# The start of a two-layer graph kernel, and the place of VectorE's node work within a step

## The chip, the cores and the metric

One core of a Trainium2 chip runs the whole program. The metric is the device time of one execution in microseconds (us). It is told as the median of runs of the same program without the profiler; one further execution was profiled, and the rows below are from that one.

## What is computed

Two message-passing layers over 6250 nodes and 206250 edges that are sorted by their destination `dst`. A node row has 160 values: 64 scalars and 32 vectors of three parts. Each layer maps every node row by a small weight matrix, gathers the mapped row of each edge's source, multiplies it by edge weights from a two-stage network, sums over the edges of a destination, and then mixes, adds and normalizes per node. Cut to what matters:

```python
def layer0(x, a, es, sh, src, dst, ...):       # es: 16 edge scalars, sh: 4 edge values, a: one value a node
    w = silu(es @ Wfc1/4) @ Wfc2/8             # 192 edge weights
    f0, f1 = x0 @ Wl1_0 * a/8, x1 . Wl1_1 * a/sqrt(32)
    e0, e1 = f0[src], f1[src]                  # gather
    mid0, mid1 = w0*e0*sh0, w3*dot(e1, sh1)/sqrt(3)
    mid2, mid3 = w1*e0*sh1, w2*e1*sh0
    n* = segment_sum(mid*, dst) / max(count(dst), 1)
    alpha = scal @ Wa * a/sqrt(96)
    return self_map(x)*a + alpha * (scal @ Wl2_s, vec . Wl2_v) * a/sqrt(96)
x = layernorm(x + layer0(...))
x = layernorm(x + layer1(...))                 # the same shape: relu, 10 edge inputs, no count, no alpha
```

## The kernel before, in words

**Chunks and steps.** The edges are cut into C = 403 chunks of 512 (four tiles of 128). Each layer is a run of steps, one for each chunk, and every engine goes through the same steps with its own instruction list: `over_steps` (L248) writes out the first 40, loops over bodies of eight, and writes out the rest. The nodes are cut into NT = 49 tiles of 128. A tile's sums are complete about every eighth step, and its node work is spread over the following steps by the offsets of L78 to L80 (`STAGE`, `CONV`, `GATE`, `MIX`, `ROOT`, ...), counted from `base[n]`.

**Engines in a step c.** SyncE (SP) issues the loads of chunk c. GpSimd (POOL) issues four indirect gathers of 128 rows each (L486), into a ring of four chunks. TensorE (PE) does `fc1` of c, `fc2` of c-1, pieces of node work, and `sum_edges` of c-2, which first waits for `acc_added` of c-4. ScalarE (ACT) applies the nonlinearity and copies node data. VectorE (DVE) does, in this order: `resid`, `norm` and `mix_in` of a tile that is due; `add_sums(c-3)` (L818 to L826, the window sums from PSUM into `acc`); `stats_in`; `gate_first`; `windows(c)`, which writes the 24-column one-hot (L781), waits for the gathered rows, and makes `sh_vec` (L766), the spread one-hot (L760) and `sh_dot` (L771); `aggregate`; `gate_second`; the products of the first half (L798, L802, L806); `gate_third`; the products of the second half; `gate_last`; `invert_std`. Each engine does its list strictly in order, and a piece that depends on another of the same engine waits on a semaphore.

**Start.** ACT loads the first table weights `nodew[0]` (L527), DVE scales them (L680, L682), and TensorE maps the 49 node tiles in 13 quads (L1094, L1095); ACT (L545) and DVE (L703, `table_pairs`) multiply pairs of tiles by `a` into `rows`, SP loads the quads into three slots (L341) and stores them to `table0` (L348). POOL makes three index patterns (L474 to L476), issues the loads of `dst`, `first` and of the second layer's weights (L478 to L482), and zeroes `acc`, 25096 columns (L483). DVE converts `dst`, and counts the edges that lie outside their window (L723 to L734), between the table pairs; TensorE adds the counts over partitions (L1100), and only if any lies outside does a general path run at the end. The gathers of layer 0 wait for all of `table0`.

**Between the layers.** The gathers of layer 1 wait for all of `table1`, whose last tile is stored by SP at step `base+17` (L399), behind the four edge loads of layer 1 (twelve DMAs).

## Time and profile before

| | us |
|---|---|
| median of 3 runs (4182.41 to 4185.05) | 4183.54 |
| the profiled execution, whole | 4190.84 |
| its span, first to last instruction | 4189.0 |

```profile
PE 3710.4 (89%) x24040; PEld 3016.8 (72%) x24040; DVE 3467.6 (83%) x12532; ACT 670.2 (16%) x1319; POOL 3115.1 (74%) x3250
PEclk9999999999999999999989999999999999999998
```

The first line is each engine's busy time, its share of the span and its instructions (PEld is TensorE's weight loading). The second is the clock that TensorE was granted, in 40 equal slices of the span and in tenths of full speed. No engine is busy all the time, and the busy shares alone don't say which one sets the pace.

### The profile page before, as it was taken

Reading aid. Unit: us, or ns where it says so; the run is one execution under the profiler, and the core shown is the slowest. Engines: PE = TensorE matmul, PEld = TensorE weight load, DVE = VectorE, ACT = ScalarE, POOL = GpSimd, SP = SyncE. Lnnn points to the kernel's source line nnn. Section 1 sums busy time; section 2 is a strip of 40 time slices with the busy share of each in tenths; the row PEclk is TensorE's granted clock in tenths of the full one; section 3 lists DMA queues with packets and bytes.
Section 4 is the critical chain, followed back from the end, with each engine's and each line's share of the span. In section 5 each row is a group of like instructions: output and inputs, shape, how many; then the busy total and the mean of one; then the engine's idle time right before and its main releaser. Section 6 shows DMA issues by size and latency. Waiting matters only on the chain.

```text
span 4189.0 us, 99099 instructions
## 1 busy us (share of the span) xinstructions
PE 3710.4 (89%) x24040; PEld 3016.8 (72%) x24040; DVE 3467.6 (83%) x12532; ACT 670.2 (16%) x1319; POOL 3115.1 (74%) x3250
## 2 busy tenths in 40 slices
PE   6888898988989999898978888988888898889888
PEld 5676676766767777676767777777777777777776
DVE  5888888888888888888868888888888888888887
ACT  1011111111121111111111111111111111111111
POOL 4777777777777777777757777777777777777776
PEclk9999999999999999999989999999999999999998
DMA  4333333333333333333322333333333333333322
GB/s 118 75 81 83 82 82 82 82 83 82 82 82 82 82 82 83 82 81 81 82 65 73 76 74 76 75 76 76 74 76 76 76 76 75 76 77 74 76 74 67
DMA packets 471037, 330.12 MB, mean 79 GB/s; under 512 B 300929, under 2 KB 412864, under 8 KB 470972
## 3 DMA queue, kind: packets, MB, share of 16 engines
q0 software_dynamic: 155488, 265.53, 24.5%
q1 hardware_dynamic: 314188, 63.60, 7.6%
q8 instruction: 27, 0.44, 0.0%
q10 hardware_dynamic: 1296, 0.24, 0.0%
q14 instruction: 38, 0.31, 0.0%
HBM read 312.94 MB, written 16.06 MB: 79 GB/s over the span
## 4 chain that ended last, share of the span: by engine, by line
POOL 24%; issue 15%; DVE 5%; DMA 3%; PE 3%; DVEq 1%; POOLq 0%; SPq 0%; ACT 0%; ACTq 0%
POOL rows L486 24%; DMA rows<-table,src 3%; DVE sh_dot L771 1%; PE bank L1140 1%; DVE hot L760 1%; DVE prod L802 1%; DVE prod L798 1%; DVEq L832 1%; PE bank L1122 1%; PE bank L1105 1%; DVE prod L806 1%; PE bank L1142 1%; DVE sh_vec L766 0%; DVE acc L826 0%; DVE acc L819 0%
## 5 line engine op out<-in xcount | busy, mean ns | idle before, releaser
L486 POOL DMA_INDIRECT rows<-table,src x3224 | 3083.4, 956 | 1054.3 <-issue 924.5
L1140 PE MATMUL bank<-hot,prod 128*128 128x96 f32 x6448 | 1414.8, 302 | 429.3 <-DVE acc L826 386.8
L1140 PEld LDWEIGHTS bank<-hot,prod 128*128 128x128 f32 x6448 | 1028.1, 198 | 653.4 <-issue 429.4
L1142 PE MATMUL bank<-hot,prod 128*128 128x48 f32 x6448 | 1154.6, 262 | 0.0
L1142 PEld LDWEIGHTS bank<-hot,prod 128*128 128x128 f32 x6448 | 1020.8, 200 | 0.0
L555 ACT ACTIVATE hidden<-bank 128x256 f32<-128x256 f32 (+1 forms) x806 | 395.6, 491 | 2979.5 <-PE bank L1105 2978.8
L1105 PE MATMUL bank<-attr,fc1w 128*128 128x256 f32 (+1 forms) x1612 | 778.4, 567 | 3.2 <-ACT hidden L555 2.5
L766 DVE TENSOR_TENSOR sh_vec<-rows,sph 128x384 f32<-128x384 f32 x806 | 449.7, 558 | 379.0 <-DMA rows<-table,src 371.8
L798 DVE TENSOR_TENSOR prod<-bank,rows 128x256 f32<-128x256 f32 x1612 | 674.5, 418 | 99.5 <-PE bank L1122 5.2
L1122 PEld LDWEIGHTS bank<-fc2w,hidden 100*128 100x128 f32 x3224 | 590.8, 203 | 230.0 <-issue 212.7
L1118 PE MATMUL bank<-fc2w,hidden 128*128 128x384 f32 x1612 | 632.4, 518 | 0.0
L1122 PE MATMUL bank<-fc2w,hidden 100*128 100x192 f32 x3224 | 628.8, 340 | 0.0
L802 DVE TENSOR_TENSOR prod<-bank,rows 128x192 f32<-128x192 f32 x1612 | 557.6, 346 | 0.0
L771 DVE TENSOR_REDUCE sh_dot<-sh_vec 128x128 f32<-128x384 f32 x806 | 471.1, 585 | 0.0
L760 DVE TENSOR_TENSOR hot<-hot,sph 128x384 f32<-128x384 f32 x806 | 444.7, 552 | 0.0
L1118 PEld LDWEIGHTS bank<-fc2w,hidden 128*128 128x128 f32 x1612 | 330.0, 205 | 147.0 <-issue 22.8
L806 DVE TENSOR_TENSOR prod<-bank,sh_dot 128x64 f32<-128x64 f32 x1612 | 342.5, 212 | 0.0
L1105 PEld LDWEIGHTS bank<-attr,fc1w 128*128 128x128 f32 (+1 forms) x1612 | 239.8, 190 | 29.1 <-ACT hidden L555 4.9
L781 DVE TENSOR_TENSOR hot<-iota,dst_rel 128x96 f32<-128x96 f32 x806 | 205.9, 255 | 23.9 <-issue 1.3
L818 DVE TENSOR_TENSOR acc<-acc,bank 64x24 f32 x806 | 129.9, 161 | 102.1 <-issue 98.0
L819 DVE TENSOR_TENSOR acc<-acc,bank 64x72 f32 x806 | 187.8, 233 | 11.1
L826 DVE TENSOR_TENSOR acc<-acc,bank 32x24 f32 x806 | 149.8, 186 | 11.1
(106 smaller groups left out, 1628.8 us busy)
## 6 DMA issues: line engine op xcount, KB each, us to landing
rows<-table,src POOLq DMA_INDIRECT x3224
attr<-in_attr SPq DMA_DIRECT2D x403, 32.0 KB
src<-in_src SPq DMA_DIRECT2D x806, 2.0 KB
sph<-in_sph SPq DMA_DIRECT2D x806, 8.0 KB
attr<-in_attr SPq DMA_DIRECT2D x403, 20.0 KB
x_in_t<-in_xt SPq DMA_DIRECT2D x49, 96.0 KB, 2.5
x_in<-in_x SPq DMA_DIRECT2D x49, 80.0 KB, 2.5
table<-maps SPq DMA_DIRECT2D x49, 80.0 KB, 2.2
```

The costliest lines, as they stand in the source:

```text
L486: return nc.gpsimd.indirect_dma_start(out=rows[:, k, t, :], out_offset=None, in_=d[f"table{l}"][0:NT * P, :], in_offset=bass.IndirectOffse ...
L555: return nc.scalar.activation(hidden[0:n, h, 0:COLS[l]], hid_ps[0:n, 0:COLS[l]], h_func[l], scale=h_scale[l])
L760: return nc.vector.tensor_tensor(hot[:, h, :, 0:SPH, :], hot[:, h, :, SPH:SPH + 1, :].broadcast_to([P, TILES, SPH, WIN]), sph[:, slot, :, ...
L766: return nc.vector.tensor_tensor(sh_vec[:, h, :, :, :], rows[:, slot, :, MUL0:FEAT].rearrange("p t (m u) -> p t m u", m=VEC), sph[:, slot, ...
L771: return nc.vector.tensor_reduce(sh_dot[:, h, :, :], sh_vec[:, h, :, :, :].rearrange("p t m u -> p t u m"), AX.X, ALU.add)
L798: nc.vector.tensor_tensor(out[:, :, 0:C_AT].rearrange("p t (s u) -> p t s u", s=2), w[:, :, 0:2 * MUL0].rearrange("p t (s u) -> p t s u", ...
L802: nc.vector.tensor_tensor(out[:, :, C_AT:D_AT].rearrange("p t (m u) -> p t m u", m=VEC), w[:, :, C_AT:C_AT + MUL1].unsqueeze(2).broadcast_ ...
L1105: return mm(hid_ps[0:n, 0:COLS[l]], fc1w[l][:, :], attr[:, slot, 0:COLS[l]], start=True, stop=True)
L1118: return mm(ps[:, 0:2 * WNUM], hidden[:, h, q * P:(q + 1) * P], fc2w[0][:, :, :].rearrange("p b n -> p (b n)"), start=True, stop=True)
L1122: last = mm(ps[:, t * WNUM:(t + 1) * WNUM], hidden[0:H[1], h, e:e + P], fc2w[1][:, 0, :], start=True, stop=True)
L1140: mm(ps[:, 0:AB_COLS], p[:, 0:C_AT], o[:, 0:SPH, :].rearrange("p b w -> p (b w)"), start=(t == 0), stop=last, skip_group_check=True)
L1142: done = mm(ps[:, AB_COLS:COUNT_COLS], p[:, C_AT:PROD], o[:, 0:SPH + 1:SPH, :], start=False, stop=last, skip_group_check=True)
```

## The change

- **Start.** SP issues the four table loads right behind quad 0, once `nodew[0]` is zeroed. ACT, not DVE, scales `nodew[0]` (two ACTIVATEs), after a one-column copy that comes early; it also issues the loads of `node_a`, `dst` and `first`. POOL zeroes `acc` ahead of its third pattern and of its sixteen weight loads. DVE zeroes `zeros` second, and TensorE leads with four products of `zeros` (128x512) into bank 7. DVE does five table pairs before its index work.
- **Counts.** The counting moves from the start to between the layers (`count_outside`, DVE), and TensorE waits for it, and adds, before its first step of layer 1.
- **DVE's step.** `add_sums(c-3)` and the one-hot of c come first, then all node pieces, then the wait for the rows (`spreads`) and the products, with nothing between. The offsets change: GATE 6 (with `base_in` at 5), MIX 7, STATS 8, ROOT and NORM 9, TRANS 10, COPY and MAPS 11. `STORE` of layer 1 is 14. In `add_window` the 64x72 addition becomes the last but one.

```diff
+    LOAD, STAGE, CONV, BASE, GATE, MIX, STATS, ROOT, NORM = 4, 4, 5, 5, 6, 7, 8, 9, 9
+    TRANS, COPY, MAPS, OUT, RESID, CLEAR = 10, 11, 11, 12, 12, 13
+    STORE = (17, 14)
...
+            load_quad(0)
+            sp.wait_ge(nodew_zeroed, 1)
+            for dst, source in table_loads:
+                sp.dma_start(dst, source).then_inc(nodew_in, 16)
+            for q in range(1, min(QUAD_SLOTS, n_quads)):
...
             nc.gpsimd.iota(row_i[:, :], pattern=[[1, P]], base=0, channel_multiplier=-1).then_inc(iota_made, 1)
+            nc.gpsimd.memset(acc[:, :, :], 0.0).then_inc(acc_zeroed, 1)
...
+            act.wait_ge(zeros_made, 1)
+            nc.scalar.copy(std[:, 0:1], zeros[:, 0:1])
...
+            act.wait_ge(nodew_in, 16 * len(table_loads))
+            nc.scalar.activation(nodew[0][:, 0, 0:MUL0], nodew[0][:, 0, 0:MUL0], ACT.Copy, scale=1.0 / math.sqrt(MUL0))
+            nc.scalar.activation(nodew[0][:, 0, MUL0:FEAT], nodew[0][:, 0, MUL0:FEAT], ACT.Copy,
+                                 scale=1.0 / math.sqrt(MUL1)).then_inc(nodew_ready, 1)
...
             nc.vector.memset(nodew[0][:, :, :], 0.0).then_inc(nodew_zeroed, 1)
+            nc.vector.memset(zeros[:, :], 0.0).then_inc(zeros_made, 1)
...
-            table_pairs(2)
+            table_pairs(5)
             dve.wait_ge(iota_made, 3)
...
                 def step(c, k, tile):
+                    if in_range(c - 3, C):
+                        add_sums(l, c - 3, k - 3)
+                    if in_range(c, C):
+                        windows(l, c, k)
                     if l == 0 and tile(RESID) is not None:
                         resid(tile(RESID))
                     if tile(NORM) is not None:
+                        invert_std(l, tile(NORM))
                         norm(l, tile(NORM))
+                    if tile(STATS) is not None:
+                        stats_in(l, tile(STATS))
+                        aggregate(l, tile(STATS))
                     if tile(MIX) is not None:
                         mix_in(l, tile(MIX))
+                    if l == 0 and tile(GATE) is not None:
+                        invert_count(tile(GATE))
+                        scale_by_a(tile(GATE))
+                        gate_in(tile(GATE))
+                    if l == 0 and tile(BASE) is not None:
+                        base_in(tile(BASE))
                     if in_range(c, C):
+                        spreads(l, c, k)
                         products(l, c, k, 0)
                         products(l, c, k, 1)
                 over_steps(dve, step, base[NT - 1] + (RESID if l == 0 else NORM))
                 if l == 0:
+                    count_outside()
                     dve.wait_ge(acc_cleared, NT)
...
+            pe.wait_ge(zeros_made, 1)
+            for _ in range(WARM):
+                mm(bank[7][:, :], zeros[:, :], zeros[:, :].unsqueeze(1).broadcast_to([P, 4, P]), start=True, stop=True)
             pe.wait_ge(nodew_ready, 1)
...
             for l in range(2):
                 if l == 1:
                     pe.wait_ge(maps_ready, NT)
+                    pe.wait_ge(counted, 1)
+                    mm(bank[1][0:1, 0:1], n_inside[:, :], ones[:, :], start=True, stop=True).then_inc(total_done, 1)
```

## Rows read from the trace of the kernel before

**Rows 1.** Page, costliest groups: operation, shapes, count | busy us, mean ns | idle before, releaser.

```profile
L486 POOL DMA_INDIRECT rows<-table,src x3224 | 3083.4, 956 | 1054.3 <-issue 924.5
L766 DVE TENSOR_TENSOR sh_vec<-rows,sph 128x384 f32<-128x384 f32 x806 | 449.7, 558 | 379.0 <-DMA rows<-table,src 371.8
L1140 PEld LDWEIGHTS bank<-hot,prod 128*128 128x128 f32 x6448 | 1028.1, 198 | 653.4 <-issue 429.4
```

**Rows 2.** The gathers' line: shortest, median, longest ns, first and last start in us.

```profile
L486 POOL DMA_INDIRECT rows<-table,src x3224: 942/946/1347, 78.4 to 4169.3; - x190
```

**Rows 3.** Timeline of POOL (start us, duration us, idle before): last gather of layer 0, first of layer 1.

```profile
2115.71 0.95 POOL L486 DMA_INDIRECT rows<-table,src  x1 [0.30 <-issue]
2143.67 0.94 POOL L486 DMA_INDIRECT rows<-table,src  x1 [27.01 <-DMA table<-maps]
```

**Rows 4.** Timeline of all engines, 0 to 33 us.

```profile
1.15 0.84 POOL L476 IOTA bound_i<- 128x392 int32 x1
1.24 0.33 DVE L672 MEMSET nodew<- 128x320 f32 x1
...
3.41 0.55 POOL L482 DMA_DIRECT2D fc1w<-in_L_fc  x1 [0.15 <-issue]
...
11.47 21.05 POOL L483 MEMSET acc<- 128x25096 f32 x1
11.88 20.69 DVE L680 TENSOR_SCALAR nodew<-nodew 128x64 f32<-128x64 f32 x1 [6.62 <-DMA nodew<-in_L_t]
...
32.67 0.69 PE L1094 MATMUL bank<-nodew,prod 96*128 96x64 f32 x2 [32.67 <-DVE nodew L682]
```

**Rows 5.** All instructions of tile nodew, 0 to 80 us: shortest, median, longest ns.

```profile
L1094 PEld LDWEIGHTS bank<-nodew,prod x66: 287/333/333, 32.7 to 73.8; 96*128 96x128 f32 x66
L680 DVE TENSOR_SCALAR nodew<-nodew x4: 186/188/20693, 11.9 to 62.9; 128x64 f32<-128x64 f32 x4
```

**Rows 6.** Table stretch: PE, PEld, DVE, ACT, POOL busy us (instructions), granted clock, DMA share, GB/s.

```profile
33.00:60.00 27.00, 27.00 (x128) 27.00 (x128) 14.41 (x27) 6.04 (x15) 0.00 (x0) 1.00 0.66 180
```

**Rows 7.** Source line L527, the table weights' loads: time from issue to landing.

```profile
DMA to landing us min/median/max: 3.7/6.3/8.9
```

**Rows 8.** Timelines of POOL and DVE in layer 0: a plain step, then one behind node work.

```profile
1517.11 0.94 POOL L486 DMA_INDIRECT rows<-table,src  x1 [0.30 <-issue]
1517.15 0.56 DVE L766 TENSOR_TENSOR sh_vec<-rows,sph 128x384 f32<-128x384 f32 x1 [0.66 <-DMA rows<-table,src]
...
1533.05 0.55 DVE L766 TENSOR_TENSOR sh_vec<-rows,sph 128x384 f32<-128x384 f32 x1
1533.35 1.07 POOL L486 DMA_INDIRECT rows<-table,src  x1 [0.30 <-issue]
```

**Rows 9.** Timelines of DVE and PE, layer 0: the addition behind node work, and its waiter.

```profile
1531.73 0.17 DVE L818 TENSOR_TENSOR acc<-acc,bank 64x24 f32 x1 [0.59 <-issue]
1532.75 0.52 PE L1140 MATMUL bank<-hot,prod 128*128 128x96 f32 x2 [2.22 <-DVE acc L826]
```

**Rows 10.** Timeline of DVE between the layers: gate pieces without chunk work between, and a normalization.

```profile
2123.30 0.15 DVE L852 RECIPROCAL small<-small 128x1 f32<-128x1 f32 x1
...
2123.99 0.31 DVE L882 TENSOR_TENSOR res_out<-maps,x_row 128x160 f32<-128x160 f32 x1
...
2135.77 0.36 DVE L878 TENSOR_SCALAR x_row<-mixed,mean_var,small 128x160 f32<-128x160 f32 x1 [0.18 <-DVE small L875]
```

**Rows 11.** Timeline of SP's DMA issues between the layers.

```profile
2135.37 0.33 SPq L402 DMA_DIRECT2D resid<-res_out  x1
...
2141.22 0.34 SPq L399 DMA_DIRECT2D table<-maps  x1
```

**Rows 12.** Groups by line, as in Rows 1: the three longest of seven counting instructions.

```profile
L723 DVE TENSOR_SCALAR inside<-dst_rel 128x1612 f32<-128x1612 f32 x1 | 1.0, 989 | 0.0
L725 DVE SCALAR_TENSOR_TENSOR inside<-dst_rel,inside 128x1612 f32<-128x1612 f32 x1 | 1.8, 1826 | 0.0
L728 DVE TENSOR_REDUCE n_inside<-inside 128x1 f32<-128x1612 f32 x1 | 1.8, 1822 | 0.0
```

## What the change should do to the time, before it was run

> **What bounds the kernel now.** I read the page's groups first. POOL's gathers are busy 3083.4 us and wait 924.5 more for nothing that the profile shows [rows 1]: after each gather 0.30 us pass until the next starts. The median gather takes 0.946 [rows 2], so one is issued every 1.25 us, a chunk takes 5.0, and a layer of 1612 gathers takes 2014 us from its first to its last. No other engine keeps POOL waiting in the steady state: DVE itself waits for gathered rows, 371.8 us in all [rows 1]. So the span is five terms. The first gather starts at 78.4 [rows 2], the last of layer 0 at 2115.7, the first of layer 1 at 2143.7 [rows 3], the last at 4169.3 [rows 2], and the span ends at 4189.0:
>
> 78.4 + 2037.3 + 28.0 + 2025.6 + 19.7 = 4189.0.
>
> Against 2014 the layers lose 23.3 and 11.6 us. That is where the gathers are longer than their median: 3083.4 - 3224 x 0.946 = 33.5 us [rows 1, 2]. A faster engine elsewhere is worth nothing unless it moves one of these five.
>
> **Why gathers get longer.** In a plain step `sh_vec` (both inputs in SBUF) starts 0.04 behind a gather's start and the gather takes 0.94. Behind node work nothing waits for rows, the DVE instruction starts at 1533.05, 0.30 ahead of the gather, ends at 1533.60, and the gather takes 1.07, 0.12 too long [rows 8]. I take from this: a DVE instruction on two SBUF tensors that spans a gather's start holds it to the DVE end less about 0.13. The Trainium skill says the same for a GpSimd instruction that reads SBUF, and that one which only writes is left alone by two-input instructions (SBUF - State Buffer, Who interferes with whom); by that rule a `tensor_scalar` from SBUF to SBUF collides with both kinds. The trace agrees: the same 0.19 us scaling took 20.69 beside the zeroing of `acc` [rows 4, 5].
>
> **Start, about -24 us.** Now `nodew[0]` lands at 11.9, but its scaling by DVE ends only with POOL's 21.05 us memset, and the first table product starts at 32.67 [rows 4]. After the change SP issues the loads behind quad 0, the last at about 3.2. Loads of this kind took 3.7 to 8.9 to land [rows 7], so 6.9 to 12.1; I take 8.3, towards the short end, because one quad is ahead of them and not three beside them. ACT's two scalings add about 0.6, and I expect the first table product at 8.9 (7.5 to 12.7). The gain is 23.8 (20 to 25), if what follows keeps its length. It has three parts.
> - The table stretch: 128 products take 27.00 us [rows 6], 0.211 each, so 49 tiles of four take 41.3. The granted clock reads 1.00 there, but the weight loads take 333 ns against 198 in the chunks [rows 1, 5]: that is the 1.2 GHz level against 2.4. I keep 41.3.
> - DVE waits for POOL's weight loads before its eighth pair. They took from 3.41 to 11.47 to issue [rows 4]; now they start behind the memset (1.2 to 22.2) and the third pattern (0.84), end at about 31, and land at 35 to 40. The eighth pair is due at 8.9 + 7 x 3.4 + 1.7 = 34.4. Pairs may be 1 to 5 late, but TensorE has eight banks, four quads, of room before it stalls. I cost it at nothing; the cover is gone if the table goes faster.
> - DVE's memsets now run beside the memset on POOL. Beside POOL's pattern write one took 0.33 and the pattern 0.84 [rows 4], so I cost this at nothing; above, it would be the whole wait (a rival).
>
> The four products on zeros use an engine that was idle until 32.67 and cost nothing. Moving the `dst` loads to ACT's queue puts two issues, about 1.2 us, ahead of a wait that lasts to 8 anyway. The first gather then comes at 78.4 - 23.8 = 54.6.
>
> **Steps, about -28 us.** In a node step today the pieces lie ahead of `add_sums`; DVE's sequencer then fetches the address with nothing queued (0.59 idle), the addition comes late, and TensorE stands 2.22 us for it [rows 9]. The granted clock falls after such gaps (slices of 0.9 throughout), the products get late, and for two or three steps DVE runs without its wait for rows and collides. After the change `add_sums` follows the products directly, and pieces fall where DVE idles: 0.66 in the plain step with a 0.26 us one-hot ahead of it [rows 8], 0.70 in the mean over 530 waits (371.8 us, [rows 1]). What is put there: the gate chain, 0.69 from its first start to the next instruction's [rows 10]; base, mix and statistics are one or two instructions each, of the kind of the 0.31 addition or the 0.36 normalization [rows 10], 0.3 to 0.6; reciprocal and norm about 0.7. Each is within about 0.1 of the idle time, so `sh_vec` stays within 0.1 of its place and keeps behind the gather's start. What remains is an instruction of the pieces themselves that spans a gather's start, the norm above all: 0 to 0.25 for each of 98. I take 0.03, 3 us, and 4 us for the first and last steps of the layers: 7 of today's 34.9. The range is 2 to 25. Nobody else waits for a piece: ACT's root and the stores have whole steps. `resid`, now behind the one-hot, is 0.31 and fits.
>
> **Between the layers, about +1 us.** TensorE's transposition of tile 47 now comes at the step of tile 48's `conv` and ahead of it, and waits for a root that ACT does behind tile 48's copy: up to 1.5 later. But SP is what ends last there: 12 edge loads lie between the `resid` store (2135.37) and the last table store (2141.22) [rows 11]. They start when tile 47's `resid` is made, about 0.6 later by my count (-1 to +3). The counting is 0.99 + 1.83 + 1.82 [rows 12] and four shorter instructions, about 6.3 in all. It lies beside the store's landing and the first gathers, 6.3 us until rows come in. One of its instructions can hold a gather (0 to 1.8, I take 0.3), and TensorE starts layer 1 some 7 us later, so the first products are 2 to 3 late, within the ring of four chunks; I add 0.5 for collisions while DVE catches up. In all +1.4 (-1 to +6).
>
> **End.** The last sum, copy, `conv`, norm and store are in the same order: 0 (-0.5 to +0.5).
>
> **Sum against the profiled span:** -23.8 - 27.9 + 1.4 = -50.3, so 4138.7. The median of the runs is 5.5 below the span; I take the same difference off it: 4183.5 - 50.3 = 4133.
>
> **Rivals.**
> - *The table goes at 2.4 GHz.* The page TensorE: Matmul & The Clock Gate (What's actually happening) of the Trainium skill says that activity releases the throttle, so products that lead would give the table the fast clock. As a mechanism here: after four large products TensorE is at the higher level and holds it. Then a quad takes not 3.4 but what DMA allows: 704 KB a quad (384 in, 320 out), 180 GB/s at a share of 0.66 [rows 6], 273 in full, 2.6 us. Now the weight wait (36) binds: SP's loads of the last two quads lie behind the store that needs DVE's pair, and with a landing, a product, a pair and a store the first gather comes at about 48. That gives 4126. Against it: 27.00 us of uninterrupted table products did not raise the clock [rows 5, 6], and DMA-bound products are sparser.
> - *The collisions move and do not go.* Pieces of 0.7 with 0.66 of room push `sh_vec` by 0.3 to 0.6, where it or the spread one-hot spans the third gather's start. Half or more of the 34.9 stays: 4143 to 4160, say 4148.
> - *DVE's memsets are held by POOL's.* Then `zeros` and the weights' zeroing end at 22.3, ACT scales at 24, and the start gains 8: 4149.
> - *Slower.* The place is the wait for rows: 441 piece visits (six in layer 0, three in layer 1, for 49 tiles). If each pushes `sh_vec` so far that a gather loses 0.2, that is 88 us, 53 more than today, against 23 at the start: 4214. It decides from 0.15 a visit. For it speaks only that the gate chain alone fills the room; against it, 0.12 was the loss at a push of 0.9 from the place of the plain step [rows 8].
> - *It does not do what it says*: the loads land no earlier, or other waits take the gathers' place, and all stays within 0.2%: 4180.
>
> **Chances.** Forecast 0.52; fast table 0.20; collisions move 0.15; memsets held 0.06; slower 0.03; nothing 0.04. The first four are faster by over 0.2% (8 us, about what a measurement of this kernel can tell from no change): 0.93; within it 0.04; slower 0.03. The range from 4118 to 4151 holds the forecast with its bounds, the fast table, the held memsets and two thirds of the moved collisions.
>
> **What would show it.** First table product near 9, first gather near 54; weight loads there of 333 ns or of 200; gathers' mean at 0.948 instead of 0.956; no 2 us wait of TensorE for `acc`, and fewer falls of the clock; DVE's waits for rows in nearly all of 806 steps; about 29 us between the layers. Wrong would be a late `nodew` landing, a long DVE memset at 1.5 us, gathers of 1.2 us behind node steps, or an eighth pair that TensorE waits for.

## The result, and the profile after

The median of the runs went from 4183.2 (4182.4 to 4185.1) to 4149.8 us (4148.9 to 4151.5): a ratio of 0.992, with an interval of 0.9903 to 0.9937. The change is faster by 33.4 us. The forecast was 4133 (4118 to 4151): the sign and the range held, and the gain was a third smaller than its 50.3.

The profiled execution after took 4148.9, with a span of 4147.0. The page's costliest groups, with columns as in [rows 1]:

```profile
L490 POOL DMA_INDIRECT rows<-table,src x3224 | 3063.2, 950 | 1033.7 <-issue 863.2
L1149 PE MATMUL bank<-hot,prod 128*128 128x96 f32 x6448 | 1395.1, 298 | 435.3 <-DVE acc L837 430.2
L1149 PEld LDWEIGHTS bank<-hot,prod 128*128 128x128 f32 x6448 | 990.7, 193 | 688.3 <-DVE prod L817 452.4
...
L774 DVE TENSOR_TENSOR sh_vec<-rows,sph 128x384 f32<-128x384 f32 x806 | 449.7, 558 | 449.5 <-DMA rows<-table,src 441.0
```

The gathers' mean is 950 ns where it was 956, and VectorE waits 441.0 us for rows where it was 371.8 [rows 1]. The start, from the timeline of all engines (start us, duration us, engine, line, operation, idle before it):

```profile
1.14 21.00 POOL L482 MEMSET acc<- 128x25096 f32 x1
1.20 0.17 DVE L681 MEMSET zeros<- 128x128 f32 x1
1.38 0.33 DVE L682 MEMSET nodew<- 128x320 f32 x1
1.42 6.50 PE L1093 MATMUL bank<-zeros 128*128 128x512 f32 x8 [1.42 <-DVE zeros L681]
...
9.00 0.26 ACT L541 ACTIVATE nodew<-nodew 128x64 f32<-128x64 f32 x1 [5.25 <-DMA nodew<-in_L_t]
...
9.16 0.27 ACT L542 ACTIVATE nodew<-nodew 128x96 f32<-128x96 f32 x1
...
9.48 0.43 PE L1105 MATMUL bank<-nodew,prod 96*128 96x64 f32 x2 [1.56 <-ACT nodew L542]
```

Against [rows 4] the reader sees the same 21 us memset on POOL, but nothing waits behind it: VectorE's memsets beside it take 0.17 and 0.33, ScalarE's scalings 0.26, and the first table product starts at 9.48 where it was 32.67. (The four products on zeros count as eight records.)

The five terms of the sum, and those of every run below. They are read as in the prediction: first and last gather of each layer, and the span's end. "Lost" is what a layer's gathers lose against one each 1.25 us; "median" is that of the timed executions (from after on the profiled one is one of them). The tail is what the four rounded terms before it leave of the span. Each row is one profiled execution.

| kernel | first gather | layer 0 (lost) | between | layer 1 (lost) | tail | span | median |
|---|---|---|---|---|---|---|---|
| before, the profile of the prediction | 78.4 | 2037.3 (23.6) | 28.0 | 2025.6 (11.8) | 19.7 | 4189.0 | 4183.2 |
| before, profiled again | 78.4 | 2035.3 (21.6) | 28.1 | 2021.2 (7.5) | 18.3 | 4181.3 | |
| forecast | 54.6 | | 29.4 | | 19.7 | 4138.7 | 4133 |
| after | 54.3 | 2028.2 (14.4) | 30.4 | 2014.5 (0.8) | 19.6 | 4147.0 | 4149.8 |
| start_alone | 52.8 | 2040.5 (26.8) | 28.9 | 2021.0 (7.3) | 18.3 | 4161.5 | 4161.6 |
| steps_alone | 78.4 | 2028.3 (14.6) | 28.3 | 2015.6 (1.9) | 19.5 | 4170.1 | 4171.9 |
| sums_first | 78.4 | 2029.7 (15.9) | 28.5 | 2015.3 (1.5) | 19.8 | 4171.6 | 4173.5 |
| no_zeros | 55.7 | 2026.8 (13.0) | 30.1 | 2015.1 (1.3) | 19.8 | 4147.5 | 4149.4 |
| zeros_longer | 51.6 | 2026.3 (12.5) | 30.1 | 2016.1 (2.4) | 19.6 | 4143.7 | 4143.1 |
| trans_later | 51.7 | 2027.3 (13.6) | 26.9 | 2016.7 (2.9) | 19.9 | 4142.5 | 4143.9 |
| interleave | 53.5 | 2021.5 (7.7) | 28.6 | 2014.5 (0.8) | 19.9 | 4138.1 | 4142.1 |
| node_dmas_early | 55.0 | 2020.3 (6.6) | 30.0 | 2016.0 (2.2) | 19.9 | 4141.2 | 4144.4 |
| all_four | 53.4 | 2015.9 (2.1) | 28.4 | 2014.6 (0.9) | 19.9 | 4132.2 | 4133.5 |
| all_counts_back | 51.6 | 2016.5 (2.8) | 26.6 | 2016.0 (2.2) | 19.6 | 4130.4 | 4133.1 |
| hot_three | 54.5 | 2198.8 (185.1) | 39.3 | 2119.1 (105.4) | 24.0 | 4435.7 | 4437.9 |

So after the change the start, layer 1 and the tail stand where the forecast had them or better. Layer 0 keeps 14.4 us of lost time, and one more microsecond lies between the layers.

How far to trust small differences: the five kernels with the step order of after and no edit aimed at its collisions (steps_alone, after, no_zeros, zeros_longer, trans_later) spread from 12.5 to 14.6 us lost in layer 0. The kernel before was timed anew beside each set of runs (4182.3, 4182.3 and 4184.7 us, for 4183.2 beside after), but after was not, and the ratios' intervals of the small edits overlap with after's. A difference against after below therefore carries 1 to 1.5 us of its own, and what an edit did is read from its term, not from its median alone.

### The profile page after: what moved, and what is told of

It is laid out like the page before. It is cut to its first block and busy times, and to the rows that moved or that the text cites. A ratio compares the mean times of both kernels' runs of the same rounds, so it can differ in the third digit from the quotient of the medians.

```text
span 4147.0 us, 99024 instructions
## 1 busy us (share of the span) xinstructions
PE 3613.8 (87%) x24048; PEld 2907.0 (70%) x24048; DVE 3414.1 (82%) x12530; ACT 670.5 (16%) x1322; POOL 3093.9 (75%) x3248
## 5 line engine op out<-in xcount | busy, mean ns | idle before, releaser
L1149 PE MATMUL bank<-hot,prod 128*128 128x96 f32 x6448 | 1395.1, 298 | 435.3 <-DVE acc L837 430.2
L1149 PEld LDWEIGHTS bank<-hot,prod 128*128 128x128 f32 x6448 | 990.7, 193 | 688.3 <-DVE prod L817 452.4
L1151 PE MATMUL bank<-hot,prod 128*128 128x48 f32 x6448 | 1126.2, 257 | 0.0
L1151 PEld LDWEIGHTS bank<-hot,prod 128*128 128x128 f32 x6448 | 987.4, 194 | 0.0
L774 DVE TENSOR_TENSOR sh_vec<-rows,sph 128x384 f32<-128x384 f32 x806 | 449.7, 558 | 449.5 <-DMA rows<-table,src 441.0
L809 DVE TENSOR_TENSOR prod<-bank,rows 128x256 f32<-128x256 f32 x1612 | 674.8, 419 | 104.2 <-PE bank L1131 1.5
L1114 PE MATMUL bank<-attr,fc1w 128*128 128x256 f32 (+1 forms) x1612 | 734.4, 538 | 3.0 <-ACT hidden L564 2.5
L1131 PEld LDWEIGHTS bank<-fc2w,hidden 100*128 100x128 f32 x3224 | 554.7, 192 | 205.9 <-issue 205.4
L1127 PE MATMUL bank<-fc2w,hidden 128*128 128x384 f32 x1612 | 616.9, 507 | 0.0
L1131 PE MATMUL bank<-fc2w,hidden 100*128 100x192 f32 x3224 | 597.7, 328 | 0.0
L813 DVE TENSOR_TENSOR prod<-bank,rows 128x192 f32<-128x192 f32 x1612 | 558.7, 347 | 0.0
L779 DVE TENSOR_REDUCE sh_dot<-sh_vec 128x128 f32<-128x384 f32 x806 | 472.1, 586 | 0.0
L768 DVE TENSOR_TENSOR hot<-hot,sph 128x384 f32<-128x384 f32 x806 | 444.1, 551 | 0.0
L1127 PEld LDWEIGHTS bank<-fc2w,hidden 128*128 128x128 f32 x1612 | 322.7, 200 | 140.2 <-issue 14.6
L817 DVE TENSOR_TENSOR prod<-bank,sh_dot 128x64 f32<-128x64 f32 x1612 | 343.7, 213 | 0.0
L1114 PEld LDWEIGHTS bank<-attr,fc1w 128*128 128x128 f32 (+1 forms) x1612 | 230.4, 183 | 28.2 <-ACT hidden L564 4.9
L1155 PE MATMUL bank<-hot,ones 128*1 128x24 f32 x3224 | 147.3, 184 | 0.0
```

The lines of the kernel that those rows point to most:

```text
L768: return nc.vector.tensor_tensor(hot[:, h, :, 0:SPH, :], hot[:, h, :, SPH:SPH + 1, :].broadcast_to([P, TILES, SPH, WIN]), sph[:, slot, :, ...
L774: return nc.vector.tensor_tensor(sh_vec[:, h, :, :, :], rows[:, slot, :, MUL0:FEAT].rearrange("p t (m u) -> p t m u", m=VEC), sph[:, slot, ...
L779: return nc.vector.tensor_reduce(sh_dot[:, h, :, :], sh_vec[:, h, :, :, :].rearrange("p t m u -> p t u m"), AX.X, ALU.add)
L809: nc.vector.tensor_tensor(out[:, :, 0:C_AT].rearrange("p t (s u) -> p t s u", s=2), w[:, :, 0:2 * MUL0].rearrange("p t (s u) -> p t s u", ...
L813: nc.vector.tensor_tensor(out[:, :, C_AT:D_AT].rearrange("p t (m u) -> p t m u", m=VEC), w[:, :, C_AT:C_AT + MUL1].unsqueeze(2).broadcast_ ...
L1114: return mm(hid_ps[0:n, 0:COLS[l]], fc1w[l][:, :], attr[:, slot, 0:COLS[l]], start=True, stop=True)
```

## Which gathers are long

I laid the start of each gather of after against VectorE's instructions. In layer 0, 104 gathers start within the spread one-hot (L768) and are together 11.5 us longer than the 0.946 median, 13 within `sh_vec` (L774, 1.3 us), 44 within the norm (L889, 1.0 us). The 285 that start within the reduction `sh_dot` (L779, one input in SBUF) and the 416 within the three products that read PSUM (L809, L813, L817) are not longer at all. One place shows the rule, in the timeline of POOL, VectorE and SyncE in step 9 of a tile:

```profile
1515.24 0.26 DVE L789 TENSOR_TENSOR hot<-iota,dst_rel 128x96 f32<-128x96 f32 x1
1515.41 0.16 DVE L886 RECIPROCAL small<-small 128x1 f32<-128x1 f32 x1
1515.84 0.36 DVE L889 TENSOR_SCALAR x_row<-mixed,mean_var,small 128x160 f32<-128x160 f32 x1 [0.27 <-DVE small L886]
1516.04 0.98 POOL L490 DMA_INDIRECT rows<-table,src  x1 [0.30 <-issue]
1516.35 0.27 PE L1185 MATMUL bank<-ident,x_row 128*64 128x128 f32 x1 [1.61 <-DVE x_row L889]
1516.78 0.56 DVE L774 TENSOR_TENSOR sh_vec<-rows,sph 128x384 f32<-128x384 f32 x1 [0.58 <-DMA rows<-table,src]
...
1517.25 0.55 DVE L768 TENSOR_TENSOR hot<-hot,sph 128x384 f32<-128x384 f32 x1
1517.32 1.30 POOL L490 DMA_INDIRECT rows<-table,src  x1 [0.30 <-issue]
```

The norm ends at 1516.20 and the gather that starts within it takes 0.98; the spread one-hot ends at 1517.80, and the gather of 1517.32 takes 1.30. Both are the VectorE end less 0.13 plus 0.946: 1516.07 - 1516.04 = 0.03, and 1517.67 - 1517.32 = 0.35. The prediction's rule for what holds a gather stands, and the 14 traces give it an edge. I took every gather that starts within a VectorE instruction with two SBUF inputs, far enough from its end for the rule to give more than 0.03 us. Of those that start 0.04 us or more behind the instruction's start every one is held; of the 173 that start less than 0.03 behind it 10 are. Within the norm the edge lies at 0.15: of 213 that start earlier one is held, from there on nearly all. All 1703 held gathers end where the rule puts them, to 0.015 us. But two rows here contradict how it was applied. `sh_vec` starts 0.74 after its gather's start of 1516.04, and not because VectorE is busy: it waits 0.58 for rows. And TensorE's transposition waits 1.61 us for the norm, a wait that the prediction did not have. These were the suspects.

## The experiments

**The two parts apart.** `start_alone` has the prologue and the counting of after with the step order of before; `steps_alone` the reverse, of which this is the core:

```diff
-LOAD, STAGE, CONV, GATE, MIX, ROOT, RECIP, NORM = 4, 4, 5, 5, 6, 7, 7, 8
-TRANS, COPY, MAPS, OUT, RESID, CLEAR = 9, 10, 11, 12, 12, 13
+LOAD, STAGE, CONV, BASE, GATE, MIX, STATS, ROOT, NORM = 4, 4, 5, 5, 6, 7, 8, 9, 9
+TRANS, COPY, MAPS, OUT, RESID, CLEAR = 10, 11, 11, 12, 12, 13
...
 # VectorE's step: add_sums, windows, then resid, norm, stats, mix, gate, base, then spreads and products
```

> The changed kernel's start and its counting between the layers, with the order of DVE's steps, their offsets and the order of the additions of the kernel before. Theory (the five terms add up, and the start is worth 24.1 us as the trace of after shows): first gather at 54.3, collisions in the gathers as in the kernel before (30 to 35 us over the median gather), total -22 against before (4161, 4157 to 4165). Rival (the start's gain is partly lost again in the layers, because a layer that begins earlier begins with the clock low and the ring not full): first gather at 54, but layer 0 longer by 5 or more than 2037, total -17 or less.

> The kernel before with the changed kernel's order of DVE's steps, offsets and additions alone; the start and the counting stay. Theory: the first gather stays at 78, layer 0 at about 2028 and layer 1 at 2014.5, TensorE's transposition waits about 77 us for x_row, the total is 10 to 20 us under before. It tells the open point: the profiled spans gave the steps 20.2 us, the medians of the runs leave only 33.4 - 24.1 + 2.4 = 12 for them. If the median says 20, before's median is understated by that comparison; if it says 12, before's profiled execution was a long one and its loop normally loses less than the 34.9 I counted.

Measured: 4161.6 (ratio 0.9951, 0.9937 to 0.9964) and 4171.9 (0.9975, 0.9965 to 0.9985), that is -20.7 and -10.4 against the 4182.3 of before in that set. Both theories held in the main. Together -31.1, near the 33.4 of the whole: the parts add to within 2.3. The start alone brings 25.6 us at the first gather; layer 0 then loses 26.8 us, against 23.6 and 21.6 in the two profiles of before, which is 3 to 5 more if one profile each can tell. The steps alone bring 10, not the 20 that the two profiled spans gave.

**Why 10 and not 20: before, profiled again.**

> The kernel before, unchanged, for a second profile. The first profile's execution was 4190.8 where 28 runs since lie between 4178.9 and 4186.6. Theory (that execution was a long one, in its layers and not at its ends): the span is 4179 to 4185, with the first gather at 78.4, the gap at 28 and the tail at 19.7 as before, and layers that lose 26 to 31 us to lengthened gathers where the first profile had 35. Rival: the profiler's executions are longer by 7 us as a rule; then 4189 again, and layers of 2037 and 2025.

Measured: 4183.1, span 4181.3. Its gathers' line, with [rows 2] to compare, and their group:

```profile
L486 POOL DMA_INDIRECT rows<-table,src x3224: 940/946/1344, 78.4 to 4163.0; - x190
```

```profile
L486 POOL DMA_INDIRECT rows<-table,src x3224 | 3076.8, 954 | 1054.6 <-issue 910.0 <-DVE prod L806 71.3 <-DMA table<-rows 45.9
```

The last gather starts 6.3 us earlier than in [rows 2], and all of it lies in the layers: 29.1 us lost for 35.4. The other 1.4 of the span are the tail's, 18.3 for 19.7, where the theory had no change. The gathers' busy time is 3076.8 for 3083.4. The first profile was a long execution in just the term that the prediction counted down from.

**The additions first.** The kernel before, with one block moved:

```diff
+                    if in_range(c - 3, C):
+                        add_sums(l, c - 3, k - 3)
                     if l == 0 and tile(RESID) is not None:
                         resid(tile(RESID))
                     if tile(NORM) is not None:
                         norm(l, tile(NORM))
                     if tile(MIX) is not None:
                         mix_in(l, tile(MIX))
-                    if in_range(c - 3, C):
-                        add_sums(l, c - 3, k - 3)
```

> The kernel before with one edit: the additions to acc stand first in VectorE's step, ahead of the residual, norm and mix pieces. Theory of the prediction (the late address fetch and the late addition make TensorE stand, the clock falls, products come late and collisions follow): TensorE's 2 us waits go, the falls of the clock drop from 92 towards 40, and a good part of the 10 us that the new order gave comes with this edit alone: total -4 to -8 against before. Rival (what counted is that pieces were moved to where VectorE is idle, and the transposition's late or early clock is beside the point): total within 2 us of before, with the step of norm still losing 5 to 8 us in each layer.

Measured: 4173.5 (ratio 0.9981, 0.9972 to 0.999), -8.8, a little over the theory's 4 to 8, of the -10.4 that the whole reordering gives. TensorE's waits of 2 us and more for `acc`, 71 in the first profile of before and 86 in the second, are 2 here (6 in steps_alone, 3 in after, but 89 in start_alone). In sum TensorE waits for `acc` no less than before (454.0 us for 386.8); it is the long waits that go. The stretches at the 1.2 GHz level fall from 92 and 86 to 36, and the mean granted clock rises from 0.944 to 0.980. Layer 1 drops to 1.5 us lost. This confirms the prediction's first link (late addition, late everything). It also shows that of all the blocks that the change moves in VectorE's step this one carries most of the gain.

**TensorE's new wait.**

```diff
-TRANS, COPY, MAPS, OUT, RESID, CLEAR = 10, 11, 11, 12, 12, 13
+TRANS, COPY, MAPS, OUT, RESID, CLEAR = 11, 11, 12, 12, 12, 13
```

> The changed kernel with TensorE's transposition and product of a node tile, and ACT's copy, one step later where it makes a difference (TRANS, COPY, MAPS = 11, 11, 12 for 10, 11, 11). Theory: the transposition now asks for x_row a step after VectorE made it, so TensorE's 77 us wait there goes, the clock falls less often behind it, layer 0's 14.4 us of lengthening drops to 3 to 8, and the transposition of tile 47 comes behind the conv of tile 48 between the layers (0 to -1.5 us): total -6 to -12 against the changed kernel, 4138 to 4144. Rival (layer 0's lengthening comes from VectorE's own node instructions that span a gather's start, not from TensorE's gap): the wait of 77 us goes but layer 0 keeps 12 to 15 us of lengthening, total within 3 us of the changed kernel.

Measured: 4143.9 (ratio 0.991, 0.9895 to 0.9925), 5.9 under after and within the theory's 4138 to 4144, and yet the theory falls: the total came out by another way. The transposition's group by line, in after:

```profile
L1185 PE MATMUL bank<-ident,x_row 128*64 128x128 f32 x49 | 13.4, 274 | 77.0 <-DVE x_row L889 77.0
```

and in this kernel:

```profile
L1185 PE MATMUL bank<-ident,x_row 128*64 128x128 f32 x49 | 13.6, 278 | 3.4 <-DVE x_row L889 3.4
```

The wait is gone and layer 0 still loses 13.6. A gap of 1.6 us on TensorE once a tile cost nothing that shows. The gain lies between the layers, 30.4 to 26.9, and at a start that differs from execution to execution (below). Between the layers after has this order (timeline, the lines of the last tiles):

```profile
2097.94 0.39 PE L1185 MATMUL bank<-ident,x_row 128*64 128x128 f32 x1 [4.37 <-DVE x_row L889]
...
2099.14 0.80 PE L1170 MATMUL bank<-convw,sums 128*128 128x162 f32 x2
...
2109.82 0.34 SPq L401 DMA_DIRECT2D table<-maps  x1
```

The transposition of tile 47 stands ahead of the `conv` of tile 48 (L1170) and holds it for 4.37 us; the last table store is issued 27.3 after the last gather's start of 2082.5. With the transposition a step later:

```profile
2090.61 0.91 PE L1170 MATMUL bank<-convw,sums 128*128 128x162 f32 x2 [1.10 <-ACT sums L576]
...
2093.02 0.39 PE L1185 MATMUL bank<-ident,x_row 128*64 128x128 f32 x1 [0.15 <-DVE x_row L889]
```

and the last store at 2103.00, 24.0 after the last gather (2079.0).

**SyncE's node transfers.** The wait of 0.58 for rows in step 9 led here. SyncE runs some three steps ahead of VectorE, so its loads of a node tile (offset 4) pass while VectorE is in step 9 of the tile before, and its stores (offset 17) in step 6 of a later one. DMA share and rate stand last in these windows of after around that step:

```profile
1514.00:1515.00 1.00, 0.74 (x3) 0.12 (x1) 0.99 (x7) 0.99 (x2) 0.70 (x2) 1.00 0.40 105
1515.00:1516.00 1.00, 0.00 (x0) 0.00 (x0) 0.69 (x5) 0.23 (x1) 0.73 (x1) 1.00 0.88 228
1516.00:1517.00 1.00, 0.65 (x6) 0.57 (x6) 0.42 (x2) 0.00 (x0) 0.96 (x1) 1.00 0.41 97
```

```diff
-            def load_edges(l, c, k):
+            def load_edges(l, c, k, node=None):
...
                 if reached(g, RING):
                     sp.wait_ge(rows_in[slot], slot_loads(g - RING, slot, 16 * TILES))
                     sp.sem_inc(turn["sp"])
+                if node is not None:
+                    node()          # this step's load_node and store_node, formerly behind the load of sph
                 sp.dma_start(*loads_of[1]).then_inc(src_in[slot], 16)
```

> The changed kernel with SyncE's node transfers (the loads of x_in_t and x_in, the stores of table1, resid1 and out) issued 1.9 us earlier in a step: ahead of the load of src instead of behind that of sph; nothing of VectorE is touched. In the trace of after, layer 0's lengthening lies at two of eight steps, step 9 of a tile (its spread one-hot costs gathers 5.7 us in 32 tiles) and step 6 (2.5 us in 18), and there sh_vec starts 0.52 and 0.39 us behind a gather's start, although VectorE stands idle for the rows. Theory (the rows land late because 176 KB of node transfers pass the DMA engines just then, 228 GB/s): moved out of the landing of a chunk's last gather, they let the rows land as in the plain steps, sh_vec starts 0.1 to 0.25 behind, layer 0's lengthening drops from 14.4 to about 6, total -7 to -9 against the changed kernel (4141 to 4143). Rival (VectorE's own chains push sh_vec): no change in steps 6 and 9, total within 2 us.

Measured: 4144.4 (ratio 0.9912, 0.9898 to 0.9925), -5.4 against after, less than the theory's 7 to 9; layer 0 loses 6.6 for 14.4, far outside the 12.5 to 14.6 of its neighbours. Step by step of eight, the median distance from a gather's start to `sh_vec` falls from 0.52 to 0.15 in the loads' step and from 0.40 to 0.11 in the stores' step. The time that gathers lose within the spread one-hot falls there from 5.9 to 0.0 and from 2.8 to 0.3 us. The same step in this kernel, VectorE and POOL:

```profile
1511.81 0.36 DVE L902 TENSOR_SCALAR x_row<-mixed,mean_var,small 128x160 f32<-128x160 f32 x1 [0.27 <-DVE small L899]
1512.25 0.56 DVE L787 TENSOR_TENSOR sh_vec<-rows,sph 128x384 f32<-128x384 f32 x1
```

```profile
1512.07 0.95 POOL L503 DMA_INDIRECT rows<-table,src  x1 [0.30 <-issue]
1513.32 0.95 POOL L503 DMA_INDIRECT rows<-table,src  x1 [0.30 <-issue]
```

`sh_vec` starts 0.18 behind its gather with no wait for rows, and both gathers take 0.95. The rows had been late because the node transfers passed the DMA engines when a chunk's last rows were landing. What remains here are about 2 us in the step of `base` and the norm's own hold.

**The chains of pieces.**

```diff
+                    if tile(NORM) is not None:
+                        invert_std(l, tile(NORM))
+                    if l == 0 and tile(GATE) is not None:
+                        invert_count(tile(GATE))
                     if in_range(c, C):
                         windows(l, c, k)
                     if l == 0 and tile(RESID) is not None:
                         resid(tile(RESID))
                     if tile(NORM) is not None:
-                        invert_std(l, tile(NORM))
                         norm(l, tile(NORM))
...
                     if l == 0 and tile(GATE) is not None:
-                        invert_count(tile(GATE))
                         scale_by_a(tile(GATE))
```

> The changed kernel with the two reciprocals (of the count in the gate's step, of the deviation in the norm's step) put ahead of the window one-hot, so that the wait of 0.26 us for an own result lies beside other work; each of those steps gives VectorE about 0.25 us more room before sh_vec. Theory (late rows, not late VectorE): the steps keep their lateness, layer 0's lengthening stays at 12 to 15 us, total within 2 us of the changed kernel (4148 to 4151). Rival (the pieces themselves push sh_vec, the case that the prediction called collisions that move): layer 0's lengthening drops by 5 to 9 us, total 4141 to 4145.

Measured: 4142.1 (ratio 0.9907, 0.9892 to 0.9922), -7.7 against after. Layer 0 loses 7.7 where it was 14.4, and 1.8 are gained between the layers, which the edit did not aim at. The lateness of the two steps stays (0.45 and 0.38), as the theory of late rows says, and still the time falls by what the rival said. Its profile gives part of the reason. The reciprocal now runs ahead of the one-hot, and the norm follows without its wait, 0.35 after the one-hot where it was 0.60:

```profile
1509.32 0.16 DVE L886 RECIPROCAL small<-small 128x1 f32<-128x1 f32 x1
1509.40 0.24 DVE L789 TENSOR_TENSOR hot<-iota,dst_rel 128x96 f32<-128x96 f32 x1
1509.75 0.36 DVE L889 TENSOR_SCALAR x_row<-mixed,mean_var,small 128x160 f32<-128x160 f32 x1
```

Only 20 gathers of layer 0 still start within the norm, at its very end, and none is longer (44 in after, 1.0 us). The spread one-hot costs 7.2 us for 11.5, in 94 cases for 104, so each hold is shorter. Half of that, 2.1 of 4.3 us, lies in the two late steps; but their cost varies as much between profiles whose step order is the same (the loads' step 3.2 to 5.9 us), so it can't be put down to the edit. Why the holds are shorter isn't shown. Neither account was complete: the late rows set where the one-hot stands, and the chains still had a share in the cost.

**The products on zeros.** `no_zeros` has `WARM = 0`, `zeros_longer` has `WARM = 7`, for 4.

> The changed kernel without the four products on zeros (WARM = 0). Theory: the clock falls to 1.2 GHz after the first few table products with or without them, so the first table product keeps its place (9.5) and the table's stretch is longer by at most the few products that ran at the faster level (4 to 12 products, 0.2 us each at most): 0 to +1 us. Rival: the zeros are worth what they were put there for, and without them the first gather comes 3 us or more later.

> The changed kernel with seven products on zeros for four, so that TensorE is busy from 1.4 us until about 8.5, close to the first table product at 9.5. In the profiles of four kernels with four products the weight loads of the table stay at the faster level (186 ns) for the first 9, 13 and 49 products, 0.9 to 6.4 us, and then go to 333 ns while TensorE is 100% busy. Theory: a shorter gap ahead of the table prolongs the fast stretch by a few us at most; first gather 51 to 54, total 0 to -3 us against the changed kernel. Rival (my second case of the prediction: products that lead hold the fast level through the table): all loads at about 190 ns, table bound by its transfers, first gather 46 to 49, total -5 to -8.

Measured: 4149.4 (0.9923, 0.9909 to 0.9936) and 4143.1 (0.9907, 0.9892 to 0.9922). Against after, four products are worth nothing in the median: without them it is 0.4 us lower. Yet without them the table runs at 333 ns from its first load on, and the first gather comes at 55.7, the latest of all runs with the new start, 1.4 behind after's; the profile shows a small price that the medians don't. With seven, the first table product follows the zeros at 9.87 without a gap, and the weight loads of the table read (shortest, median, longest ns):

```profile
L1105 PEld LDWEIGHTS bank<-nodew,prod x66: 186/333/333, 9.9 to 47.0; 96*128 96x128 f32 x66
```

The median is still 333 ns, the level of 1.2 GHz. The table falls to it after 50 of 196 weight loads, 6.5 us in, just behind the first wait for data:

```profile
16.11 0.47 PE L1105 MATMUL bank<-nodew,prod 96*128 96x64 f32 x2 [0.64 <-DMA prod<-in_xt]
```

In profiles with four products on zeros it fell after 49 loads (trans_later, there too behind a wait of 0.81 for data), and after 9 (after), 3 (node_dmas_early), 19 (interleave), 25 (start_alone) and 10 (hot_three), in these five while TensorE had not been idle since the table's first product. The other two profiles with seven products kept the fast level for 52 and 64 loads and lost it right behind a wait for data of 0.93 and 1.07. So it lasted 6.5 us or more in three of three with seven products, and in one of six with four. With four products the same start leaves the first gather anywhere from 51.7 to 55.0, and a difference of 3 us there between two profiles says nothing of their edits. The 6.7 us of `zeros_longer` against after go beyond its start's 2.7 and layer 0's 1.9; some of it may be such chance. That three more products prolong the fast stretch is likely from the count above, but by how much they shorten the run stays open. The rival of a table at 2.4 GHz throughout held in no run.

**The price of a pushed step.**

```diff
+                for j in range(2):          # into scratch that nothing reads
+                    nc.vector.tensor_tensor(
+                        pad[:, h, j, :, :], iota[:, :].unsqueeze(1).broadcast_to([P, TILES, WIN]),
+                        dst_rel[:, bass.ds(at, TILES)].unsqueeze(2).broadcast_to([P, TILES, WIN]), ALU.is_equal)
                 nc.vector.tensor_tensor(
                     hot[:, h, :, SPH, :], iota[:, :].unsqueeze(1)...
```

> The changed kernel with the window one-hot made three times (twice into scratch that nothing reads), 0.52 us more on VectorE ahead of sh_vec in each of 806 steps. It prices the prediction's case of slower. In after VectorE's idle time before sh_vec is, by step of eight, 0.03, 0.33, 0.57, 0.80, 0.66, 0.23, 0.37, 0.15 in layer 0 and 0.08, 0.18, 0.78, 0.91, 0.87, 0.97, 0.80, 0.46 in layer 1. Theory (what fits in the idle time is free; what is pushed past it costs by the gather's start that the spread one-hot then spans, 0.1 to 0.3 a step): five steps of eight in layer 0 and two in layer 1 are pushed, 343 steps at 0.10 to 0.25: +35 to +85 against the changed kernel, more in layer 0 than in layer 1, and the gathers' mean rises from 950 to 960 to 976 ns. Rival 1 (VectorE's added time is simply added): 0.52 x 806 = +419. Rival 2 (the ring of four chunks takes it up): within 5 us.

Measured: 4437.9 (ratio 1.0601, 1.0583 to 1.0619), +288, far from all three expectations. The layers lose 185.1 and 105.4 us. Only 76.6 of this are held gathers; their mean of 970 ns is what the theory had. The rest, some 214 us, is POOL waiting beyond its usual 0.30 between gathers. It shows in the second row below, the wait for a free ring slot; the usual 0.30 is in each of its 409 cases, and in after the same row reads 118.2 us in 388 cases:

```profile
POOL rows L491 <- issue: 875.6, 2813, 2.0
POOL rows L491 <- DVE prod L822: 317.7, 409, 4.7
```

So VectorE is late, but not because it is busy. Its share of busy time is 82%, as in after. Its first addition of a step waits with no releaser that the profile shows (issue), first in this kernel and then the same instruction in after:

```profile
L834 DVE TENSOR_TENSOR acc<-acc,bank 64x24 f32 x806 | 128.8, 160 | 318.5 <-issue 312.7 <-PE bank L1156 2.5 <-PE bank L1160 2.1
L829 DVE TENSOR_TENSOR acc<-acc,bank 64x24 f32 x806 | 128.6, 160 | 20.9 <-issue 9.6 <-PE bank L1151 3.0 <-PE bank L1155 2.0
```

The 312.7 us are 90 waits of about 3.5, and all 90 lie at the first addition of a loop body of eight steps. Two later additions wait 58.6 and 39.2 us more where they had no such wait. One of the 90, in VectorE's timeline:

```profile
1543.06 0.22 DVE L822 TENSOR_TENSOR prod<-bank,sh_dot 128x64 f32<-128x64 f32 x1
1546.11 0.17 DVE L834 TENSOR_TENSOR acc<-acc,bank 64x24 f32 x1 [2.83 <-issue]
1547.49 0.17 DVE L836 TENSOR_TENSOR acc<-acc,bank 1x24 f32 x1 [1.21 <-issue]
```

The page's table of DMA queues (packets, MB, share) shows what passes there. The queue that brings instructions, in this kernel and in after:

```profile
q14 instruction: 480, 3.93, 0.3%
q14 instruction: 38, 0.31, 0.0%
```

In after this queue is silent from 293 us, about where the loop begins to repeat, to the end of layer 0. In hot_three it brings about five packets of 8 KB in every pass of the loop, two of them within the wait at the pass's beginning. VectorE's pass has 293 instructions in layer 0 and 270 in layer 1, for 277 and 254 in after, and no longer stays loaded. So the run did not price what it was made for: the 0.43 us that the two extra one-hots keep VectorE busy in a step (349.0 in 806) come with about 4.5 us of instruction loading in every eight steps. What the busy time alone would cost stays open, for the theory as for the prediction's case of slower. The mean clock fell to 0.888; how much that contributes was not separated.

**The four edits together, and the counting.** `all_four` joins `trans_later`, `interleave`, `node_dmas_early` and `zeros_longer`. `all_counts_back` also puts the outside count back into the prologue, between VectorE's last table pairs, with its product behind the table.

> The changed kernel with the four edits that each gave something alone: the transposition a step later, SyncE's node transfers ahead of src, the two reciprocals ahead of the window one-hot, seven products on zeros. Theory (four separate causes, the terms add up): first gather 51.6 to 55 (the table's fast stretch varies between executions), layer 0 at 2017 to 2019 (3 to 5 us over 2014), gap 26 to 28, layer 1 at 2014.5 to 2016, tail 19.6: span 4129 to 4136, 14 to 20 us under the changed kernel. Rival (the edits take the same microseconds, since each alone already gave 6 to 8): 4139 or more.

> The kernel with the four edits, and the counting of outside edges back in the prologue, between VectorE's last table pairs. Theory (the prediction cost the move of the counting at 0 to 1.8 us between the layers and nothing at the start): the gap between the layers is shorter by 0 to 1, layer 1's first fifty steps lose 1 us less, and the first gather stays, as VectorE is idle 8 of 10 us there: total 0 to -2 against the four edits. Rival (at the start it is on the path, because the last pairs wait behind it): first gather 2 us or more later, total +1 to +4.

Measured: 4133.5 (ratio 0.9873, 0.9857 to 0.989) and 4133.1 (0.9875, 0.9858 to 0.9891). `all_four` is 16.3 us under the changed kernel and 51 under before in the same set. Its gathers lose 2.1 and 0.9 us, so hardly anything is left to win from collisions. The place of the counting is worth nothing that can be told (0.3 us): between the layers 1.8 are gained, and layer 1 loses 1.3 more.

## Why the prediction was right, and where it was off

- **What bounds the kernel**: right. Every edit that changed the time changed one of the five terms. Only in `hot_three` did POOL wait for another engine, VectorE, which stood for its own instructions.
- **Start, -23.8**: right. First table product at 9.48 (forecast 8.9; the loads landed at 9.0, not 8.3), first gather at 54.3 (54.6). That the two agree so well is in part luck: the product came 0.6 late, and from there to the first gather it took 44.8 for 45.7, with nine loads at the fast level that the forecast did not have; the same start gave 51.7 to 55.0 in other profiles. No VectorE memset was held, and TensorE never waited for a pair.
- **Steps, -27.9**: the step that failed. The losses fell by 20.2 from the profile that it was counted from (35.4, which the prediction rounded to 34.9, to 15.2), and by 13.9 from the second one. It failed in three places. First, "7 of today's 34.9" counted down from a long execution; 29.1 is what a second profile shows. Second, "what remains is an instruction of the pieces themselves" took each late `sh_vec` for a VectorE piece ahead of it. In two steps of eight it waited for rows that SyncE's node transfers delayed, which the order of VectorE doesn't touch. Together 15.2 us remained and not 7, so 8 us less gain. Third, "nobody else waits for a piece" was false: TensorE's transposition comes one step behind the norm as it did before, but the norm now lies later in its step, and TensorE stood for it 48 times, 77.0 us in all, where it was 2 times and 5.5. This cost nothing inside the layer that shows. The first link, the late addition behind node pieces, was right (`sums_first`).
- **Between, +1.4**: +2.4. The mechanism was named (the transposition of tile 47 ahead of the `conv` of tile 48) and under-sized: "up to 1.5 later" was 4.37. Moved, it gave 3.5 back there, though only 2.0 with the other edits (28.4), and `interleave`, which leaves it in place, reads 28.6. The parts don't split cleanly: the counting alone made 28.9 of 28.0, the steps alone 28.3, both 30.4.
- **End, 0**: right (19.6 for 19.7), as far as one profile tells: before's second one has 18.3.
- **Sum against the span**: the prediction took 5.5 off because before's median lay that far below its profiled span. After's median lies 2.8 above its own. This alone is 8.3 of the 16.8 us by which the forecast missed; another 8.3 are the terms (4147.0 against 4138.7), the rest is rounding. But the first 8.3 are no separate cause. An execution's time is 1.8 and 1.9 above its span in the two profiles (4190.84 for 4189.0, 4148.92 for 4147.0); the 5.5 were the length of before's profiled execution once more. Counted from its second profile the terms are -24.1 at the start, -13.9 in the layers, +2.3 between and +1.3 at the end, -34.4 in all, near the -33.4 of the medians. So 14.0 of the 15.9 by which these terms miss the forecast's -50.3 are the steps.
- **Rivals**: *collisions move and do not go* (4148) came closest to the truth in its number, and in part in its mechanism: in layer 0 the one-hot spans the third gather's start as it said. Its cause, pieces of 0.7 in a room of 0.66, is only a part of it. The fast table did not happen throughout in any run, and the held memsets are excluded by the rows above. Where the table did run fast for 6.5 us, its transfers stopped it, as that rival said. The slower case did not come, and no run prices it: `hot_three` was slowed by instruction loading.
- **Its signs**: weight loads of 333 ns and the gathers' mean (950 ns for 948) came as said. The falls of the clock went from 92 to 38, TensorE's waits of 2 us for `acc` from 71 to 3. VectorE's waits for rows were to come in nearly all of 806 steps and came in 657.

## What to carry to other kernels

Count a gain down from more than one profiled execution: the collision term differed by 6 us between two profiles of the same kernel, as much as whole edits are worth. When an instruction starts late, read what ended its wait before crediting the work ahead of it: rows that are late point to the transfers of the queue that runs ahead, and shifting those by 2 us was worth 5.4, half of what VectorE's reordering gave. An experiment that pads an engine with extra work changes more than its busy time: before its price is believed, the waits that the profile gives no releaser for and the instruction queue have to be compared. Here sixteen more instructions in a loop body made VectorE load its instructions anew in every pass.

## What the runs showed of the hardware

- In layer 0 of after, a gather is held only by VectorE instructions with two SBUF inputs or by the norm's `tensor_scalar` from SBUF to SBUF, to the instruction's end less 0.13: 1.30 and 0.98 us for 0.946. The 701 gathers that start within a reduction or a PSUM-reading product are not lengthened. The Trainium skill's page SBUF - State Buffer (Who interferes with whom) has a two-input VectorE instruction contend with a GpSimd instruction that reads SBUF, a `tensor_scalar` able to, and a `tensor_reduce` never; the trace agrees with all three.
- The hold has an edge. Over the 14 traces a gather that starts less than 0.03 us behind the start of a two-input instruction is held in 10 of 173 cases, from 0.04 on in every case; for the norm the edge is at 0.15. A plain step, whose `sh_vec` starts just behind a gather, is on the free side of it.
- The granted clock fell from the 2.4 to the 1.2 GHz level 0.3 to 2.8 us into the table in five profiles while TensorE was busy without a gap with small products, and at 6.5 to 9.5 us right behind a wait of 0.6 to 1.1 in four others. The Trainium skill's page TensorE: Matmul & The Clock Gate (What's actually happening) has activity release the throttle; here uninterrupted activity of this kind did not keep it released.
- When node transfers of 176 KB passed just then (the core's DMA at 228 GB/s and a share of 0.88), `sh_vec` started 0.52 us behind a gather's start instead of 0.15.
- With 277 and 254 instructions in a pass of VectorE's loop the instruction queue moved nothing once the loop repeated in layer 0 (after); with 293 and 270 (hot_three) it brought about 40 KB in every pass and VectorE stood about 4.5 us for it.
